# Cross-attention with a routed FFN on one core: batch-wise work of ScalarE ahead of the exp, the next tile's mask at the end of the step

### What does this kernel compute?

```python
# attention, on layernorm(x), ctx, mask
Q = queries @ Wq + bq; K = keys @ Wk + bk; V = values @ Wv + bv
scores = jnp.einsum('bik,bjk->bij', Q, K) / SCALE
scores = jnp.where(mask == 0, -jnp.inf, scores)
probs = jax.nn.softmax(scores, axis=-1)
context = jnp.einsum('bij,bjk->bik', probs, V)
x = x + layernorm(context) * ln_gamma + ln_beta
# FFN, on xt = layernorm(x)
gates = softmax(xt @ wg); expert_idx = argmax(gates)
# each token goes to its expert while pos < C = 1024
h = relu(einsum('ecm,emh->ech', disp, w1) + b1[:, None, :])
eo = einsum('ech,ehm->ecm', h, w2) + b2[:, None, :]
x = x + eo[slot] * gate_val
```

### What does the change do?

The context's high and low parts are made in three pieces instead of two (row blocks 0 to 2, 3 to 7, 8 to 12), the last of them in step r = 0 of the batch itself. On ScalarE, the second half of ctxT_hi (r = 2), the second and third pieces of ctx_hi (r = 3 and 0) and the copies of xnT_hi (r = 1) stand ahead of the exp; the qk copies and the first piece of ctx_hi (r = 2) stand behind it. The normalisation of x (r = 0), the first half of ctxT_hi (r = 1) and the sums kb_sum (r = 3) stand between the exp and the copy of attn. The mask of the next tile is made last in the step. The normalisation of x goes from VectorE to ScalarE, one step earlier, with its statistics on VectorE between the low parts of the probabilities. TensorE transposes the normalised x in the middle of step r = 1 and makes the qk product in the middle of step r = 2; the low parts on VectorE move with them. x is held twice, so its load is issued in r = 0. GpSimd's addition of beta comes earlier in its step. The loop over `probs_high` is the loop of before under a name.

```diff
-HALVES = [(0, 7), (7, JT)]
+PARTS = [(0, 3), (3, 8), (8, JT)]
...
-    if tile_ok(t - 3):
-        out.append(("xn2", t - 3, 0))
     if batch_ok(b):
         if r == 1:
             out += [("xn", b, 0), ("xn", b, 1)]
         if r == 2:
             out += [("qk", b, 0), ("qk", b, 1)]
+    if tile_ok(t - 3):
+        out.append(("xn2", t - 3, 0))
...
+                if 0 <= b < NB - 2 and r == 0:
+                    sp.wait_ge(S["kb_sum_set"], at.count(lambda t: QT * (t // QT + 1)))
+                    sp.dma_start(xb[b % 2], x_v[at.value(lambda t: t // QT + 2)]).then_inc(x_in[b % 2], 16)
...
+                if batch_ok(b + 1) and r >= 2:
+                    low_part((b + 1) % 2, r - 2, at.count(lambda t: len(PARTS) * (t // QT + 1) + r - 1))
+                if batch_ok(b) and r == 0:
+                    low_part(b % 2, 2, at.count(lambda t: len(PARTS) * (t // QT + 1)))
...
+            def ctxT_high(at, par, k):
+
+                act.wait_ge(ctxT_in[k], at.count(lambda t: 16 * (t // QT + 2)))
+                a.activation(ctxT_hi[par][:, k, :], ctxT_raw[par][:, k, :], ACT.Copy) \
+                    .then_inc(S["ctxT_hi_done"], 1)
+
+            def ctx_high(par, h, batches):
+
+                j0, j1 = PARTS[h]
+                full = min(j1, JF)
+                loads = 2 if j1 == JT else 1
+                act.wait_ge(ctx_in[h], 16 * loads * batches)
+                last = a.activation(ctx_hi[par][:, j0:full, :], ctx_raw[par][:, j0:full, :], ACT.Copy)
+                if j1 == JT:
+                    last = a.activation(ctx_hi[par][0:JR, JF, :], ctx_raw[par][0:JR, JF, :], ACT.Copy)
+                last.then_inc(S["ctx_hi_done"], 1)
...
             def step(at):
                 t, b, r = at.t, at.batch, at.quarter
...
                     evac(at, g, t, 1, attnT_hi[:].rearrange("p k q -> p (k q)"), turn[TURN_NO[g] % 2][:, 0:KT * P])
                 for c in range(NC):
                     if tile_ok(t - 1):
-                        g = ("probs", t - 1, c)
-                        bank = turn[TURN_NO[g] % 2]
-                        if c < NC - 1:
-                            dst, src = probsT_hi[:, 4 * c:4 * c + 4, :].rearrange("p j q -> p (j q)"), bank[:]
-                        else:
-                            dst, src = probsT_hi[0:JR, JF, :], bank[0:JR, 0:P]
-                        evac(at, g, t, 1, dst, src)
-                    if batch_ok(b + 1) and r == 3:
-
-                        act.wait_ge(S["kb_prod_set"], at.count(lambda t: t // QT + 2))
-                        a.activation(xb[:, c, :], xb[:, c, :], ACT.Copy, accum_out=kb_sum[:, c:c + 1]) \
-                            .then_inc(S["kb_sum_set"], 1)
+                        probs_high(at, c)
+                if batch_ok(b + 1) and r == 1:
+                    for k in range(KT):
+                        g = ("xn", b + 1, k)
+                        evac(at, g, t, QT, xnT_hi[:, k, :], turn[TURN_NO[g] % 2][:])
+                if batch_ok(b + 1) and r == 2:
+                    ctxT_high(at, (b + 1) % 2, 1)
+                if batch_ok(b + 1) and r == 3:
+                    ctx_high((b + 1) % 2, 1, at.count(lambda t: t // QT + 2))
+                if batch_ok(b) and r == 0:
+                    ctx_high(b % 2, 2, at.count(lambda t: t // QT + 1))
                 if tile_ok(t):
                     act.wait_ge(S["max_neg"], at.count(lambda t: t + 1))
                     a.activation(probs[:], probs[:], ACT.Exp, bias=negmax[:, t % 2:t % 2 + 1],
...
                     act.wait_ge(S["below_set"], at.count(lambda t: t // QT))
                     a.activation(gates[:].rearrange("p i e -> p (i e)"), below[:].rearrange("p i e -> p (i e)"),
                                  ACT.Exp).then_inc(S["gates_done"], 1)
+                if batch_ok(b + 1) and r == 2:
+                    qk_high(at, 0)
+                    ctx_high((b + 1) % 2, 0, at.count(lambda t: t // QT + 2))
+                    qk_high(at, 1)
                 if tile_ok(t - 3):
                     g = ("xn2", t - 3, 0)
                     evac(at, g, t, 1, xn2T[:].rearrange("p k q -> p (k q)"), turn[TURN_NO[g] % 2][:, 0:KT * P])
-                if tile_ok(t + 1):
-                    mask_prep(at)
-                if batch_ok(b + 1):
-                    high_part(at, (b + 1) % 2, r)
+                if batch_ok(b + 1) and r == 0:
+                    act.wait_ge(S["shift_set"], at.count(lambda t: t // QT + 2))
+                    for i in range(QT):
+                        xi = xb[(b + 1) % 2][:, i, :]
+                        last = a.activation(xi, xi, ACT.Identity, bias=shiftx[:, i:i + 1], scale=rstdx[:, i:i + 1])
+                    last.then_inc(S["xnorm_done"], 1)
+                if batch_ok(b + 1) and r == 1:
+                    ctxT_high(at, (b + 1) % 2, 0)
+                if batch_ok(b + 1) and r == 3:
+                    act.wait_ge(S["kb_prod_set"], at.count(lambda t: t // QT + 2))
+                    for i in range(QT):
+                        xi = xb[(b + 1) % 2][:, i, :]
+                        a.activation(xi, xi, ACT.Copy, accum_out=kb_sum[:, i:i + 1]).then_inc(S["kb_sum_set"], 1)
                 if tile_ok(t - 1):
                     act.wait_ge(S["sum_inv"], at.count(lambda t: t))
                     act.wait_ge(S["out_full"], at.count(lambda t: t))
                     a.activation(attn[:], outp[:, 0:D], ACT.Copy, scale=rsum[:, (t - 1) % 2:(t - 1) % 2 + 1]) \
                         .then_inc(S["attn_ready"], 1)
-                if batch_ok(b + 1) and r == 2:
-                    qk_high(at, 0)
-                    qk_high(at, 1)
                 if tile_ok(t - 3):
                     act.wait_ge(S["small_full"], at.count(nth(SMALL_NO, ("logits", t - 3), t)))
                     if (t - 3) % QT == 0 and t - 3 > 0:
                         act.wait_ge(S["below_set"], at.count(lambda t: (t - 3) // QT))
                     a.activation(logits[:, (t - 3) % QT, :], small[:, 0:EXPERTS], ACT.Copy) \
                         .then_inc(S["logits_read"], 1)
-                if batch_ok(b + 1):
-                    if r == 1:
-                        for k in range(KT):
-                            g = ("xn", b + 1, k)
-                            evac(at, g, t, QT, xnT_hi[:, k, :], turn[TURN_NO[g] % 2][:])
+                if tile_ok(t + 1):
+                    mask_prep(at)
...
+            def token_stats(at, i):
+
+                b = at.batch + 1
+                if i == 0:
+                    dve.wait_ge(x_in[b % 2], at.count(lambda t: 16 * ((t // QT + 1) // 2 + 1)))
+                last = v.bn_stats(bnx[:, i, :], xb[b % 2][:, i, :])
+                if i == QT - 1:
+                    last.then_inc(S["bnx_set"], 1)
+
+            def token_moments(at):
+
+                dve.wait_ge(S["bnx_set"], at.count(lambda t: t // QT + 2))
+                for i in range(QT):
+                    last = v.bn_aggr(mvx[:, i, :], bnx[:, i, :])
+                last.then_inc(S["mvx_set"], 1)
+                dve.wait_ge(S["mvx_set"], at.count(lambda t: t // QT + 2))
+                v.tensor_scalar_add(vex[:], mvx[:, :, 1], EPS).then_inc(S["varx"], 1)
...
+                stats = batch_ok(b + 1) and r == 0
                 if tile_ok(t - 1):
                     dve.wait_ge(S["exp_done"], at.count(lambda t: t))
                     v.reciprocal(rsum[:, (t - 1) % 2:(t - 1) % 2 + 1], rowsum[:, (t - 1) % 2:(t - 1) % 2 + 1]) \
...
                 if tile_ok(t - 1):
                     probs_low(at, 1)
                 router(at, 1)
+                if stats:
+                    token_stats(at, 0)
                 if tile_ok(t - 3):
                     dve.wait_ge(S["x1_done"], at.count(lambda t: t - 2))
                     v.bn_stats(bn2[:], x1).then_inc(S["bn2_set"], 1)
                 if tile_ok(t - 1):
                     probs_low(at, 2)
                 router(at, 2)
+                if stats:
+                    token_stats(at, 1)
                 if tile_ok(t - 3):
                     bn2_set, = at.ahead(dve, lambda t: t - 2)
                     dve.wait_ge(*MET)
...
                 if tile_ok(t - 1):
                     probs_low(at, 3)
                 router(at, 3)
+                if stats:
+                    token_stats(at, 2)
                 if tile_ok(t - 3):
                     dve.wait_ge(S["mv2_set"], at.count(lambda t: t - 2))
                     v.tensor_scalar_add(ve2[:], mv2[:, 1:2], EPS).then_inc(S["var2"], 1)
                     v.tensor_copy(row[k][:, i, D:D + 1], mv2[:, 0:1])
                 router(at, 4)
+                if stats:
+                    token_stats(at, 3)
                 if tile_ok(t) and r == 0:
                     dve.wait_ge(S["kb_sum_set"], at.count(lambda t: QT * (t // QT + 1)))
                     TS(kb16[b % 2][:], kb_sum[:], bqk[:], SCALE, ALU.add, ALU.mult).then_inc(S["kb_set"], 1)
...
                     dve.wait_ge(S["max_raw"], at.count(lambda t: t + 1))
```

(120 more changed lines are left out.)

### What did one profiled run look like?

One profiled execution on the slowest core, in us unless ns is written; L12 is line 12 of the kernel. 1 busy time (PEld: TensorE's weight loads), 2 busy tenths in 40 slices (PEclk: granted clock), 3 DMA queues, 4 the chain that ended last, 5 costly groups with the idle time before them and its releaser, 6 DMA issues. The chain is left out here.

```text
span 1410.6 us, 23671 instructions
## 1 busy us (share of the span) xinstructions
PE 1269.9 (90%) x8625; PEld 1175.0 (83%) x8625; DVE 952.8 (68%) x2408; ACT 711.1 (50%) x1271; POOL 562.6 (40%) x532
## 2 busy tenths in 40 slices
PE   5899999999899999899998999998299999999996
PEld 4788888888889888898888988897188999998996
DVE  3566767667676677666767677756368777777774
ACT  4565665656655656556666566554023433333331
POOL 3142443443434443443434435334214543463342
PEclk8999999999999999999999999999599999999998
DMA  5856625345253344434444344431313212321200
GB/s 167 278 184 186 227 85 194 128 127 202 88 194 129 127 160 133 167 109 170 145 150 167 104 171 140 137 133 42 109 47 116 90 57 94 112 102 50 94 31 12
DMA packets 96706, 181.90 MB, mean 129 GB/s; under 512 B 8624, under 2 KB 76566, under 8 KB 96464
## 3 DMA queue, kind: packets, MB, share of 16 engines
q1 hardware_dynamic: 90448, 166.31, 35.5%
q0 software_dynamic: 6144, 14.09, 2.7%
HBM read 149.38 MB, written 33.82 MB: 130 GB/s over the span
## 5 line engine op out<-in xcount | busy, mean ns | idle before, releaser
L883 PE MATMUL outp<-ctx_hi,probsT_hi 128*128 128x256 f32 (+1 forms) x832 | 244.2, 294 | 0.0
L885 PE MATMUL outp<-ctx_hi,probsT_lo 128*128 128x256 f32 (+1 forms) x832 | 234.1, 281 | 0.0
L884 PE MATMUL outp<-ctx_lo,probsT_hi 128*128 128x256 f32 (+1 forms) x832 | 233.3, 280 | 0.0
L514 ACT ACTIVATE probsT_hi<-turn 128x512 fp32r<-128x512 f32 (+1 forms) x256 | 132.3, 517 | 183.1 <-PE turn L937 181.7
L883 PE MATMUL scores<-ctxT_hi,qkT_hi 128*128 128x402 f32 x512 | 204.7, 400 | 3.6 <-DVE rowmax L724 2.0
L643 DVE TENSOR_TENSOR probsT_lo<-turn,probsT_hi 128x512 fp32r<-128x512 f32 (+1 forms) x256 | 150.6, 588 | 80.0 <-ACT probsT_hi L514 74.8
L1198 ACT ACTIVATE hid_hi<-hid 128x512 fp32r<-128x512 f32 x128 | 80.9, 632 | 242.2 <-DVE hid L1246 242.2
L572 ACT ACTIVATE probs<-probs,negmax 128x1608 f32<-128x1608 f32 x64 | 105.0, 1641 | 161.0 <-DVE negmax L734 161.0
L885 PE MATMUL scores<-ctxT_hi,qkT_lo 128*128 128x402 f32 x512 | 181.9, 355 | 0.0
L884 PE MATMUL scores<-ctxT_lo,qkT_hi 128*128 128x402 f32 x512 | 181.9, 355 | 0.0
L883 PEld LDWEIGHTS outp<-ctx_hi,probsT_hi 128*128 128x128 f32 (+1 forms) x832 | 157.0, 189 | 2.8
(11 more groups left out here) (159 smaller groups left out, 3254.8 us busy)
## 6 DMA issues: line engine op xcount, KB each, us to landing
mask_in<-in_mask_BxSxS_ik SPq DMA_DIRECT2D x64, 800.5 KB, 4.8
ctxT_lo_raw<-in_ctx_1024T SPq DMA_DIRECT2D x32, 804.0 KB, 7.6
room<-in_L_ffn_w SPq DMA_DIRECT2D x16, 1024.0 KB, 5.7
ctx_lo_raw<-in_ctx SPq DMA_DIRECT2D x16, 896.0 KB, 7.3
ctx_lo_raw<-in_ctx SPq DMA_DIRECT2D x16, 640.0 KB
slots<-blank SPq DMA_DIRECT2D x8, 1040.0 KB, 10.8
rows<-slots SPq DMA_DIRECT2D x16, 520.0 KB, 3.5
room<-in_x SPq DMA_DIRECT2D x16, 512.0 KB, 4.8
```

The source lines that it names most:

```text
L514: a.activation(out, in_, kw.pop("func", ACT.Copy), **kw).then_inc(S["turn_evac"], 1)
L883: mm(out, w_hi, m_hi, start=first, stop=False)
L884: mm(out, w_hi, m_lo, start=False, stop=False)
L885: return mm(out, w_lo, m_hi, start=False, stop=last)
```

### How long did it take before?

| what | value |
|---|---|
| median of 3 runs | 1408.62 us (1408.55 to 1408.97) |
| the profiled execution's own time / its span | 1412.77 us / 1410.6 us |
| TensorE (PE) busy | 1269.9 us, 90% |
| VectorE (DVE) busy | 952.8 us, 68% |
| ScalarE (ACT) busy | 711.1 us, 50% |
| GpSimd (POOL) busy | 562.6 us, 40% |
| exp, 64 times | 105.0 us, 1641 ns each; 161.0 us idle before them |
| copies of probsT_hi, 256 times | 132.3 us; 183.1 us idle before them |

### Faster or slower?

Faster: a run takes 3.5% less time than it did.

The changed kernel takes 1359.92 us, the median of four runs (1358.29 to 1360.91), against 1408.8 us for the kernel before, measured beside it: the ratio is 0.9645, with a 95% interval of 0.9625 to 0.9666. That is 49 us less, far more than the 7 us forecast, and outside the range of 1384 to 1418 us.

What follows compares the result with a forecast made beforehand. The prediction took TensorE to bound the attention stage: 4.3 us of waits a batch go, 3.8 us come back, and 0.5 us x 15 batches gives about 7 us. It forecast 1401 us, range 1384 to 1418 us.

Steps and rivals of the forecast that it cites:

- the 7 us forecast: Whole kernel: net gain of 0.5 us for each of 15 batches, about 7 us; chance of faster 0.62.
- the price of what comes back: TensorE's waits in the attention stage: new or remaining delays return 3.8 us a batch of the 4.3 us removed.
- the waits for the attn copy (37.5 us) and for xnT_lo (26.5 us): TensorE's seam between steps, ahead of attn's transpose: both waits should largely go, 64.0 us together, 4.3 us a batch.
- 0.5 us at three seams: Evacuation of attn's transpose: the mask ahead of it holds the bank TensorE needs, 1.5 us a batch.
- the attn copy stays 0.4 us late behind the kb sums: ScalarE's queue at the end of a step: the attn copy still comes 0.4 us late after the kb sums.
- the later xn of the second norm: VectorE: next batch's statistics partly precede this xn; 1.2 us delay against 0.4 us slack costs 0.8 us a batch.
- the xn and qk groups in the middle of the step: TensorE mid-step: these groups, and the transposes behind them, wait for VectorE's low parts, 1.1 us a batch.

### Why was the prediction wrong?

The main cause of the 49 us is the place of the mask alone. ScalarE works through its queue in order, and before the change each step made the next tile's mask, 1.62 us, ahead of the copy of attn, for which TensorE stood waiting; the mask itself was taken up 7.8 us after it was done (519.48 to 527.33 us). With only the mask moved to the end of the step, the kernel took 1360.3 us, ratio 0.9644, where the whole change has 0.9645. With everything of the change but that move it took 1405.6 us, ratio 0.9976. The Trainium skill, "TensorE: Matmul & The Clock Gate", section "Architectural detail: the array is 16× 32×32, not 1× 128×128", says that ScalarE's queue is a strict FIFO; the traces agree: in the kernel before the last product that the attn copy needs ended at 518.43 us, and the copy started at 520.81 us, when the mask and the batch's slice were through.

The step that failed is the price of what comes back. The prediction took 4.3 us of waits a batch away and put 3.8 us a batch back, 57 us for 15 batches, so that 7 us were left. Measured, all waits of TensorE in the attention part were 79.6 us before and 42.3 us after. The two waits that the change removes were 64.0 us of it, so 26.7 us net came back (79.6 - 64.0 = 15.6, and 42.3 - 15.6 = 26.7), 1.8 us a batch, and the waits fell by 37.3 us. A second step was missing: the sum has no term for TensorE's clock, and 13.5 us came as shorter busy time for the same matmuls. The direction was right, and for the attn copy also the cause; the size was not in the sum.

Point by point:

- The prediction named the waits for the attn copy (37.5 us) and for xnT_lo (26.5 us) at the end of a step as what would go. Right: 8.7 us are left of the first and nothing of the second. It named ScalarE's order as the cause of the first only, and gave the second to the moved normalisation and transposes. Wrong in that part: with the mask moved alone the second fell to 3.8 us, because the xnT_hi copies stood behind the mask too, and with the transposes put back to the end of the step it was 3.9 us.
- It said that 0.5 us at three seams, 1.5 us a batch, comes back because the whole mask now stands ahead of the evacuation of attn's transpose. The three seams are right and the size was too high: TensorE waits 0.33, 0.32 and 0.21 us for attnT_lo at them, 0.9 us a batch, and 0.6 us a batch more than before. Another 6.6 us of this wait fall in the last three steps, where the kernel before waited 5.8 us for attnT_lo and probsT_lo.
- It said that the attn copy stays 0.4 us late behind the kb sums. Measured: 8.7 us, 0.6 us a batch, but none of it behind the kb sums. It stands at the end of step r = 0, behind the normalisation of x (2.08 us) that the change gave to ScalarE; that slice had no price in the sum.
- It gave 0.8 us to the later xn of the second norm. About right: 9.7 us in the attention part, 0.65 us a batch.
- It gave 1.1 us a batch, 16.5 us, to the xn and qk groups in the middle of the step. Wrong: 4.1 us came, all for the xn groups. And the smaller waits behind the same two groups at their old place, 2.8 us for xnT_lo and 3.7 us for qkT_lo, went; so this move took 2.4 us away where the forecast had it cost 16.5 us.
- The clock stood at nothing in the sum, though the trace of the kernel before has a mean granted clock of 0.962. The attention part fell 20.5 us short of full clock in stretches at 1.2 GHz, one of them right behind a seam where TensorE had worked 1.09 of 3.00 us; after the change it fell 3.4 us short.
- The attention part begins 3.4 us earlier in the changed kernel, which the prediction didn't have. With only the mask moved it begins 0.2 us earlier and with everything but that move 1.8 us, so most of this comes from the other moves; which of them is not shown.

What the runs leave open is when a wait is followed by a stretch at 1.2 GHz. In the kernel before, the twelve stretches start behind six of the 15 waits for xnT_lo (1.7 us each but for one of 2.5 us), behind five of the 30 waits for the attn copy (1.3 us), and behind the last wait (3.8 us). The changed kernel with its mask back in front waits 63.2 us at 47 seams and has five such stretches, four of them behind waits of 1.7 us and one in the last steps, 10.2 us short of full clock in all. Waits of the same length were followed by full clock in one place and by half in another, so the rate between waits and clock can't be read from these runs.

### What carries over to other kernels?

Between the last input that a waiting engine needs and the instruction that serves it, an in-order engine should hold no work that has slack. Give each instruction of such a queue two numbers, when it is ready and when its result is first used, and move the one with the most slack behind the urgent one, before rearranging anything else. A wait on a second engine may be the same wait one link further on: follow it back through that engine's own idle time. Price a piece of work at its new place by what stands behind it there, and take off the waits that it leaves behind at the old one. And where the trace shows stretches at half clock behind waits, count them in the gain of any change that shortens the waits.

### What did the runs show of the hardware?

A tiny VectorE instruction took 3 us beside GpSimd. The row for `over` (128 x 4 elements) has a median of 0.165 us in the kernel before; after the change the median is 2.914 us and the longest 4.486 us. In the trace after the change 15 of its 16 instances start within 0.1 us of a ctx_lo subtraction of GpSimd and end with it. Here the longest:

```profile
920.14 4.49 DVE L863 TENSOR_SCALAR over<-place 128x4 f32<-128x4 f32 x1
```

```profile
920.06 4.53 POOL L504 TENSOR_TENSOR ctx_lo<-room,ctx_hi 128x2048 fp32r<-128x2048 f32 x1
```

In 14 of the 15 TensorE waited no more than 0.4 us at the seam behind it, but in this one attnT_lo came late in VectorE's queue and TensorE stood still for 3.7 us. The kernel before has the same kind of wait at its end, 3.8 us for probsT_lo, with another VectorE instruction beside such a subtraction (4.51 us from 973.76 us on); in the other steps this row takes 0.47 to 1.71 us, most often 0.48:

```profile
974.61 3.94 DVE L691 SCALAR_TENSOR_TENSOR row<-scaled,rstd,xres 128x256 f32<-128x256 f32 x1
```

The Trainium skill, "GPSIMD Engine Reference", section "1. Specifications", says that GpSimd shares its SBUF interfaces with VectorE, with contention for VectorE instructions in a 2-port perf mode or with two SBUF inputs. The last row, which reads the two tiles scaled and xres, agrees; for `over` no row shows in which mode it ran. No run here took GpSimd's instruction away.

Cutting the waits by less than half brought nearly the whole gain here: with 0.67 us less of mask at the old place, 38.2 of the 64.0 us of the two waits were left, and the kernel was still 3.4% faster, with 21 of the 49 us of the attention part coming as shorter busy time.
